# Adding each group's product to its nodes straight from the TensorE bank, in its own batch

### What is the reference?

```python
xn = _layernorm(x)
# graph layer: h = xn @ W; per edge, softmax over the edges of one destination
alpha = leaky_relu(a_src[src] + a_dst[dst], 0.2)
ex = exp(alpha - segment_max(alpha, dst)[dst])
coef = ex / (segment_sum(ex, dst)[dst] + 1e-16)
gnn = segment_sum(h[src] * coef[:, :, None], dst) + bias
# mixer: Q, K = elu + 1; KV and Z over all nodes; two layer norms and an MLP
mix = xn + layernorm(relu(concat([xn, layernorm(msg @ Wm)]) @ W1) @ W2)
x = x + gnn + mix
x = x + slice_attention(_layernorm(x))
```

### What does the change do?

VectorE reads the 125 partitions of sums from the bank itself, six of the eight groups in the batch that makes them and two in the next. ScalarE copies partitions 96 to 125 only, for the continued row. TensorE reuses a bank only after both. The window registers are loaded in pairs beside other work on VectorE; ScalarE stages the logits of its windows two batches ahead. On TensorE the transposes of `n1` and the first product with `w1` move behind the transposes of the scan, and the last two mixer steps of VectorE (`n2s`, `mo`) move to the next batch, with the store one tile late (into a buffer with one more tile).

```diff
         def _(pe):
...
                 pe.wait_ge(S["part_saved"], b * B + (B + g - 1 if g < 2 else B + g - 2))
+                pe.wait_ge(S["part_added"], b * B + (B + g - 1 if g < 2 else B + g - 2))
...
-                elif n is not None:
-                    pe.wait_ge(S["n1_ready"], n + 1)
-                    for m in range(KD):
-                        la = t_.transpose(M1[:, m * P:(m + 1) * P], n1[:, m * 128:(m + 1) * 128], ident[0:P, 0:P])
-                    la.then_inc(S["n1_turned"], 1)
-                    for c in range(KD):
-                        t_.matmul(M0[0:P, :], xm[j][:, c * P:(c + 1) * P], w1[:, c, :], start=(c == 0), stop=False)
                 pe.wait_ge(S["scans_done"], b * 2 + 2)
...
                 elif n is not None:
+                    pe.wait_ge(S["n1_ready"], n + 1)
+                    for m in range(KD):
+                        la = t_.transpose(M1[:, m * P:(m + 1) * P], n1[:, m * 128:(m + 1) * 128], ident[0:P, 0:P])
+                    la.then_inc(S["n1_turned"], 1)
+                    for c in range(KD):
+                        t_.matmul(M0[0:P, :], xm[j][:, c * P:(c + 1) * P], w1[:, c, :], start=(c == 0), stop=False)
                     pe.wait_ge(S["n1T_ready"], n + 1)
...
         def _(act):
...
-                act.wait_ge(S["part_added"], b * B + g + 1)
                 act.wait_ge(S["main_done"], b * B + (2 * B + g + 1))
-                s.activation(part[:, g, :], psP[BANK[g]][0:P1, 0:MW], ACT.Copy).then_inc(S["part_saved"], 1)
+                s.activation(part[96:P1, g, :], psP[BANK[g]][96:P1, 0:MW], ACT.Copy).then_inc(S["part_saved"], 1)
...
-                    stage_logits(b + 1)
-                    apart_from_nodes(b + 1, 1 - u, dst_next, 0)
+                    copy_nodes(b + 1)
+                    apart_from_nodes(b + 1, 1 - u, dst_next, 0)
...
+                if ahead:
+                    stage_logits(b + 2, w)
                 save(b, 5)
...
         def _(dve):
...
                 dve.wait_ge(S["part_saved"], b * B + (i + 1))
                 dve.wait_ge(S["part_added"], b * B + i)
-                a = acc[:, bass.ds(w[i % BH], 1), :].rearrange("p a n -> p (a n)")
-                d.tensor_tensor(a, a, part[0:P, i % B, :], ALU.add).then_inc(S["part_added"], 1)
+                a = acc[:, bass.ds(w, 1), :].rearrange("p a n -> p (a n)")
+                d.tensor_tensor(a, a, psP[BANK[i % B]][0:P, 0:MW], ALU.add).then_inc(S["part_added"], 1)
...
+                w = windows(b, B - 2, 2)
...
+                w = w + windows(b, B, 2)
...
-                w = windows(b, 0)
-                for i in (4, 5):
-                    added(b, i, w)
+                for i in range(2):
+                    added(b, B - 2 + i, w[i])
                 weigh(0)
                 weigh(1)
-                for i in (6, 7):
-                    added(b, i, w)
                 if not last:
                     onehots(b + 1, o, 0)
-                    onehots(b + 1, o, 1)
+                added(b, B, w[2])
                 weigh(2)
+                x = windows(b, B + 2, 2)
+                added(b, B + 1, w[3])
...
+                added(b, B + 2, x[0])
+                weigh(3)
+                y = windows(b, B + 4, 2)
+                added(b, B + 3, x[1])
                 if not last:
-                    onehots(b + 1, o, 2)
-                weigh(3)
+                    onehots(b + 1, o, 1)
...
+                added(b, B + 4, y[0])
...
-                w = windows(b, 1)
-                for i in (8, 9):
-                    added(b, i, w)
-                if n is not None:
-                    dve.wait_ge(S["wm_done"] if u == 0 else S["w2_done"], n + 1)
-                    statistics(u, n * 2 + u, (M0 if u == 0 else M1)[0:P, 0:D])
-                for i in (10, 11):
-                    added(b, i, w)
+                added(b, B + 5, y[1])
+                if n is not None and u == 0:
+                    dve.wait_ge(S["wm_done"], n + 1)
+                    statistics(0, n * 2, M0[0:P, 0:D])
                 if n is not None and u == 1:
-                    dve.wait_ge(S["n2_ready"], n + 1)
-                    d.tensor_tensor(n2s[:], n2[:], rows[:, 1, :], ALU.mult).then_inc(S["n2_scaled"], 1)
...
+                    dve.wait_ge(S["w2_done"], n + 1)
+                    statistics(1, n * 2 + 1, M1[0:P, 0:D])
```

More of the change, by code:

```diff
@@ L52, in program @@
     xnT_d = nc.dram_tensor("xnT_d", (NT + 2, 128, KD * P), F32, kind="Internal").ap()
-    mix_d = nc.dram_tensor("mix_d", (N, D), F32, kind="Internal").ap()
+    mix_d = nc.dram_tensor("mix_d", (N + P, D), F32, kind="Internal").ap()
     xpx_d = nc.dram_tensor("xpx_d", (N, D), F32, kind="Internal").ap()
@@ L735, in steps, with closing @@
                 body(b, b // 4, b % 4, None, None, None, b == NB - 1)
+        def closing(b, r, n, nk, j):
+            if n is not None:
+                return (n, nk, j) if r % 2 == 0 else None
+            return (NT, NT // 2, 0) if b == 2 * NT else None
         def loaded(k, r, ahead=0):
@@ L768, in _ @@
             sp.sem_inc(mo_out, 16)
+            sp.sem_inc(xr_in[1], 16)
             def step(b, k, r, n, nk, j, last):
@@ L775, in step @@
                     edge_loads(b + 2, (r + 2) % 4)
+                tail = closing(b, r, n, nk, j)
+                if tail:
+                    m, _, mj = tail
+                    sp.wait_ge(S["mo_ready"], m + 1)
+                    sp.wait_ge(mo_out, m * 16 + 16)
+                    sp.sem_inc(S["mo_free"], 1)
+                    sp.dma_start(mix_d[bass.ds(m * P, P), :], mo[1 - mj][:]).then_inc(mo_out, 16)
                 if n is not None and u == 0:
@@ L781, in step @@
                     sp.dma_start(xm[j][:], xnT_d[bass.ds(n + 2, 1), :, :].rearrange("a p n -> (a p) n")).then_inc(xm_in[j], 16)
[L782 to L785, removed]
             steps(sp, step)
@@ L788, in _ @@
                 sp.wait_ge(xm_in[u], 16 * (NT // 2 + 1))
-            sp.wait_ge(mo_out, 16 * NT + 16)
+            sp.wait_ge(mo_out, 16 * (NT + 1) + 16)
         @block.gpsimd
@@ L878, in step @@
                     pe.wait_ge(S["qq_ready"], n + 1)
+                    pe.wait_ge(S["n2_ready"], n + 1)
                     for i, w in enumerate((kvd, ksd)):
@@ L924, in _ @@
             act.sem_inc(S["part_saved"], B)
-            act.sem_inc(S["n2_scaled"], 1)
+            act.sem_inc(S["n2_ready"], 1)
             act.sem_inc(S["mo_free"], 1)
@@ L929, in _, with windows, copy_nodes, stage_logits @@
             act.wait_ge(S["consts"], 3)
[L931 to L936, removed]
+            def windows(b, h):
+                return nc.values_load_multi_w_load_instructions(sched[0:1, 1, bass.ds(b * B + (B + h * BH), BH)], engines=(act.engine,), min_val=0, max_val=NT)[1]
+            def copy_nodes(b):
                 s.activation(nodes[:], wbneg[0:P, bass.ds(b * B, B)], ACT.Copy).then_inc(S["nodes_ready"], 1)
+            def stage_logits(b, w):
                 if not (isinstance(b, int) and b == 0):
                     act.wait_ge(S["adE_done"], b)
+                    act.sem_inc(v["apart"], 1)
                 for g in range(B):
@@ L986, in source_logits @@
                              ACT.Copy).then_inc(S["asc_ready"], 1)
-            stage_logits(0)
+            stage_logits(0, windows(0, 0) + windows(0, 1))
+            copy_nodes(0)
             for c in range(2):
@@ L992, in _ @@
             source_logits(0, 16 * BT)
+            stage_logits(1, windows(1, 0) + windows(1, 1))
             def step(b, k, r, n, nk, j, last):
@@ L1000, in step @@
                     s.activation(qrl[:], M0[:, 0:KD * P], ACT.Relu).then_inc(S["qparts_ready"], 1)
-                elif n is not None:
+                if not last:
+                    copy_nodes(b + 1)
+                    apart_from_nodes(b + 1, 1 - u, dst_next, 0)
+                if n is not None and u == 1:
                     act.wait_ge(S["n1_turned"], n + 1)
                     s.activation(n1T[:], M1[:, 0:KD * P], ACT.Copy).then_inc(S["n1T_ready"], 1)
-                if not last:
-                    stage_logits(b + 1)
-                    apart_from_nodes(b + 1, 1 - u, dst_next, 0)
                 act.wait_ge(S["eprep_done"], b + 1)
@@ L1024, in step @@
                     onehots_T(b + 1, 1)
+                ahead = not (isinstance(b, int) and b >= NB - 2)
+                if ahead:
+                    w = windows(b + 2, 0)
                 save(b, 1)
@@ L1030, in step @@
                     la.then_inc(S["hT_ready"], 1)
-                for g in range(2, 5):
+                save(b, 2)
+                if ahead:
+                    w = w + windows(b + 2, 1)
+                for g in range(3, 5):
                     save(b, g)
@@ L1073, in onehots, with windows @@
                                 dloc[:].rearrange("p g t -> p (g t)")[:, q].unsqueeze(2).broadcast_to([128, 4, P1]), ALU.is_equal)
-            def windows(b, h):
```

(55 more changed lines are left out.)

### What did one profiled run look like?

The page is one execution under the profiler, slowest core; times in us unless marked ns, Lnnn a source line. Parts: engine busy times, 40 slices in busy tenths (PEclk is TensorE's granted clock), DMA queues, the critical chain, the costliest instruction groups (busy, mean ns, idle before and its releaser), DMA issues. The chain is left out here.

```text
span 3136.7 us, 61127 instructions
## 1 busy us (share of the span) xinstructions
PE 2223.0 (71%) x10014; PEld 1580.4 (50%) x10014; DVE 2110.9 (67%) x4722; ACT 1638.6 (52%) x4994; POOL 1980.1 (63%) x2148
## 2 busy tenths in 40 slices
PE   2677467777767776776777777677777765488879
PEld 1344245555555555555555555555555544255558
DVE  2667467676767767677767767677676767588834
ACT  1344156565666656556565656656565655266600
POOL 4544177767676767676677676777767666477700
PEclk8899578888888888888888888888888887699969
DMA  8533266666565656566556655666656666233217
GB/s 185 134 103 103 51 148 134 142 136 135 135 139 136 142 131 137 134 142 136 133 133 143 136 133 132 138 142 141 134 133 138 136 132 113 84 107 100 77 56 204
DMA packets 414866, 403.61 MB, mean 129 GB/s; under 512 B 166836, under 2 KB 357546, under 8 KB 414463
## 3 DMA queue, kind: packets, MB, share of 16 engines
q0 software_dynamic: 83728, 239.39, 34.6%
q1 hardware_dynamic: 311230, 138.06, 18.2%
q10 hardware_dynamic: 19630, 23.82, 2.4%
HBM read 342.68 MB, written 58.35 MB: 128 GB/s over the span
## 5 line engine op out<-in xcount | busy, mean ns | idle before, releaser
L799 POOL DMA_INDIRECT ring<-h_tab,recb x1664 | 1611.6, 969 | 718.8 <-issue 447.9
L843 PE MATMUL pB_P<-ring,oh 128*126 128x273 f32 x3328 | 1055.5, 467 | 395.1 <-DVE ring L1150 367.3
L843 PEld LDWEIGHTS pB_P<-ring,oh 128*126 128x126 f32 x3328 | 723.9, 228 | 615.0 <-issue 448.7
L1085 DVE TENSOR_TENSOR acc<-acc,part 125x273 f32 x836 | 371.5, 444 | 316.4 <-issue 197.2
L964 ACT ACTIVATE part<-pB_P 126x273 f32<-126x273 f32 x832 | 328.3, 398 | 480.8 <-PE pB_P L843 456.5
L1150 DVE TENSOR_TENSOR ring<-ring,pB_C 128x1024 f32<-128x1024 f32 x416 | 496.0, 1213 | 8.0 <-ACT pB_C L1008 7.9
L949 ACT ACTIVATE away<-dstb,nodes 125x256 bf16<-125x256 int16 x832 | 352.6, 495 | 15.3 <-DMA dstb<-dsti_d 15.3
L1072 DVE TENSOR_TENSOR oh<-pB_C,dloc 128x504 f32<-128x504 f32 x416 | 272.0, 675 | 0.0
L954 ACT ACTIVATE ohT<-away,epsc 125x1024 bf16<-125x1024 bf16 x208 | 236.5, 1137 | 0.1
L872 PE MATMUL pB_C<-ident,scb 64*128 64x64 f32 x208 | 46.3, 307 | 167.6 <-DVE scb L1121 167.6
L937 ACT ACTIVATE nodes<-wbneg 125x8 f32 (+1 forms) x104 | 21.7, 209 | 246.7 <-issue 246.7
(11 more groups left out here) (363 smaller groups left out, 3957.0 us busy)
## 6 DMA issues: line engine op xcount, KB each, us to landing
dstb<-dsti_d SPq DMA_DIRECT2D x832, 62.5 KB
ring<-h_tab,recb POOLq DMA_INDIRECT x1664
recb<-rec SPq DMA_DIRECT2D x832, 4.0 KB
penb<-pen SPq DMA_DIRECT2D x832, 8.0 KB
swT_d<-swT ACTq DMA_DIRECT2D x50, 250.0 KB, 3.0
swT<-swT_d SPq DMA_DIRECT2D x50, 250.0 KB, 3.0
node_d<-srow SPq DMA_DIRECT2D x50, 132.8 KB
ownc<-node_d SPq DMA_DIRECT2D x50, 132.8 KB
```

What stands on the lines that cost most here:

```text
L799: pool.indirect_dma_start(out=ring[u][:, g * T + t, 0:ROW], out_offset=None, in_=h_tab[:, :], in_offset=bass.IndirectOffsetOnAxis(ap=recs[ ...
L843: last = t_.matmul(psP[BANK[g]][0:P1, 0:MW], oh[u][:, g * T + t, :], ring[u][:, g * T + t, :], start=(t == 0), stop=(t == T - 1))
L1085: d.tensor_tensor(a, a, part[0:P, i % B, :], ALU.add).then_inc(S["part_added"], 1)
```

### How fast was the old version?

| what | before |
|---|---|
| time, median of 3 runs | 3128.57 us (3122.58 to 3132.02) |
| profiled execution, its time and span | 3138.39 us, 3136.7 us |
| busy: TensorE, VectorE, ScalarE, GpSimd | 71%, 67%, 52%, 63% of the span |
| batches in the stretch 1000 to 2000 us (count of the scan in L1118) | 45 |
| busy in 1560 to 2560 us: TensorE, VectorE, ScalarE, GpSimd | 725, 700, 599, 707 us of 1000 |
| granted TensorE clock in that stretch | 0.85 |

### What did the forecast say?

The edge loop, with VectorE's serial path, sets the time: 104 batches of 22.2 us. Removing 3.3 us of waits and taking 2.3 back leaves 1.0 us a batch, about 100 us: 3030 us predicted, range 2940 to 3120.

### What happened to the run time?

Change in run time: +1.6%.

The changed kernel takes 3178.22 us (median of 4 runs, 3169.80 to 3179.90) against 3128.94 us before: ratio 1.0155, 95% interval 1.0131 to 1.0179. It is slower, where faster was forecast.

The account below looks back on a forecast made before the run.

Parts of the forecast that it names:

- What the loop is bound by: Edge loop, 22.2 us a batch: no engine full, VectorE carries the serial path and stands idle about 30%.
- Gathers as the floor at about 20.0 us a batch: GpSimd's gathers follow each other with 0.3 us between, so a batch cannot fall much below 20.0 us.
- The waits removed, put at 3.3 us a batch: VectorE's register loads (86.4), back-to-back additions (34.4), half the transpose wait (57.6): about 150 us per 1000 us.
- I take 2.3 us back: New waiting of additions for product and copy of their own batch: 2.3 us, leaving 1.0 us a batch gained.
- the sixth product: Even batches: it stands behind the mixer's 1.13 us product, about 2 us of new waiting near the batch's end.
- ScalarE's one-hot work: Odd batches: the first addition waits for it; no separate size given, within the 2.3 us taken back.
- The way to the other side named at 3200 us: Three held banks make TensorE and VectorE wait for each other every group: 4 us given back, about 3200 us; slower 0.16.

### Why was the prediction wrong?

The main cause: the change makes each addition part of the batch that produces it, behind ScalarE's copy of the same bank, and VectorE, which carries the serial path, stands still for that copy 185 us in every 1000 us, partly because ScalarE reaches it late and partly because the product itself is late. With the whole new order kept and only the additions put half a batch behind again, through a copy in SBUF, the kernel took 3027 us; with the additions in their own batch, through the same copy, 3157 us. The additions' place alone costs about 130 us, more than the rest of the change brings.

- **What the loop is bound by: right.** No engine is full; the serial path on VectorE sets the time. Its idle time tells the story: about 301 us per 1000 us before (699 busy) and 322 after (678 busy), with the same instructions for each batch.
- **Gathers as the floor at about 20.0 us a batch: not contradicted.** The fastest kernel measured took 20.7 us a batch, with GpSimd's wait for products down to 47 us per 1000 us from 98, and ScalarE waiting for gathered rows 85 us.
- **The waits removed, put at 3.3 us a batch: right in kind, too large as time.** Register loads ahead of the additions went from 86.4 to 3.6 us per 1000 us, back-to-back additions from 34.4 to 9.8, and the wait ahead of the second `zz` from 57.6, of which the forecast counted half, to under the list: 3.7 us a batch. (The forecast put that last wait to TensorE's transposes; the row names the small product of the next batch's records, which stands right behind them.) But a wait removed is not as much time gained. With all the moves kept and the additions still half a batch behind, these waits were gone too, and a batch got only 1.3 us shorter (21.99 to 20.70; the kernel went from 3137 to 3027 us), as VectorE's wait ahead of `qq` grew to 98.7 us per 1000 us and ScalarE began to wait for gathered rows. The forecast's own floor of 20.0 us left room for about 2.2.
- **"I take 2.3 us back": this term failed.** Additions wait 185.2 us per 1000 us for copies where they had waited 14.5, which is 3.8 us more in each of 45 batches. On top come 41.8 us (0.9 a batch) ahead of `qq`, where VectorE waits for ScalarE, and 23.2 us (0.5 a batch) of register loads that the scans hide only in part. The sum is 5.2 us a batch. Against it stand the 3.7 us and two waits that the forecast had not counted, ahead of the mixer's statistics and of its scaling (44.5 and 14.7 us per 1000 us, 1.3 a batch). That leaves about 0.3 us a batch lost; the batches measured 0.35 us longer (21.99 to 22.33).
- **Where the term was mis-sized.** In the even batch the sixth product was seen rightly: it waits behind the mixer's product, and the addition's wait is 2.53 us. (It was counted as two matmuls of 0.47 us; a group's product is four, which took 1.94 us in the batch shown.) But the additions of the first three groups wait there too, 2.06 us together, and the forecast had nothing for them. In the odd batch the forecast named ScalarE's one-hot work but gave it too little: 2.55 us ahead of the first group's addition and 1.13 us ahead of the third group's. ScalarE works through a one-hot of 1.14 us and four more steps of 1.69 us together before it copies a product finished some 2.4 us earlier. With VectorE reading first and ScalarE's copy of the first six groups behind it, the kernel took 3073 us, so the order of the two readers is worth about 105 us (112 by the ratios to the kernel before).
- **What stays after that.** Between 3073 and 3027 us lie 46 us. VectorE's waits for the product itself, 134 us per 1000 us in that kernel, are the likely rest; moving the sixth addition alone to the next batch brought 15 us, as the odd batches lost most of what the even ones gained. How the rest divides was not settled.
- **The way to the other side named at 3200 us: the size was near, the mechanism was mostly another.** It had TensorE and VectorE wait for each other over held banks. TensorE's wait for additions is 24 us per 1000 us, and with the banks free after the copy the kernel still took 3157 us, 21 us less. VectorE waited, and for a third engine's copy.

No run let the two readers go at once: every kernel kept them in an order, so none shows what a collision does. The Trainium skill, "PSUM — Partial Sum Buffer", section "PSUM bank collisions raise a hardware error", asks for a semaphore between two engines that access one bank in the same 32 partitions, two reads included; the copy's partitions 96 to 125 overlap the addition's 0 to 124.

### What carries over to other kernels?

When work is taken out of a buffer and put directly behind its producer, count every wait that the new place brings, also those for an engine whose result is not used; a deferred step that looked like a needless copy may be what keeps the serial engine free of its neighbours' queues. Where two engines must read one bank in turn, let the one on the serial path go first: here VectorE first and ScalarE waiting took 105 us less than the other way round. Do not add up removed waits as time either; others grow in their place, up to the next bound. A change with several parts is best tried part by part: here the moves brought 110 us, and the direct addition in its own batch took it all and more.

### What did the runs show of the hardware?

Of these widths the length of an instruction hardly depends on where or on how many partitions it reads: the addition of 273 columns took 437 ns from the bank and 444 ns from SBUF, the copy 390 ns on 30 partitions and 398 ns on 126. A wait cost more on one engine than on the other: with ScalarE standing 177 us per 1000 us for VectorE, the kernel took 105 us less than with VectorE standing 185 us for ScalarE. Register loads put beside VectorE's scans are not fully hidden: two of them left 10 us per 1000 us ahead of the second scan in the changed kernel and 27 us in the fastest one, three left 45 us.
